# A second buffer for x: the next batch is loaded in step one and normalised in step five of six

### What is the reference?

```python
def _L0_conv_ref(x, sin, cos, mask, wq, bq, wk, bk, wv, bv, lepe_w, lepe_b, wo, bo):
    q = x @ wq.T + bq
    k = (x @ wk.T + bk) * scaling
    v = x @ wv.T + bv
    lepe = conv 5x5, depthwise (v, lepe_w) + lepe_b
    # 12 heads of 64 channels
    qr = qh * cos + rotate_every_two(qh) * sin
    kr = kh * cos + rotate_every_two(kh) * sin
    attn = softmax(einsum('bnld,bnmd->bnlm', qr, kr) + mask, axis=-1)     # L = 1024 positions
    out = einsum('bnlm,bnmd->bnld', attn, vr)                             # heads side by side
    return (out + lepe) @ wo.T + bo

# _gn: mean and variance over 32 groups of 24 channels and all positions
return x + _L0_conv_ref(_gn(x), ...)
```

### What was edited?

x gets two buffers: `xin` in float32, where it is loaded and scaled, and `xn` with the two fp16 parts, which the projections read. Both x loads go to step one (slots 4 and 5) and the single channel tiles' loads for the statistics are gone, as these read `xin`. Means, averages, scaling and split go to step five; its projections (`SHARE_PRE`) end at slot 15. Step six has projections from slot 0 (`SHARE_LAST`), with a wait for each split tile. To make room, the fp16 parts of k and q lie in `kq_swap`, and the inverse row sums go straight to the output tile. The output stage begins with five sixths of its first two tiles, and the next batch's first score no longer waits for the last two evictions, which its second score waits for. The stores of the result and of the split weights are issued by ScalarE and SyncE in place of GpSimd.

```diff
-LATE = 7
...
+FREE_OEV = 3
...
 SHARE = (9, 9, 9, 9, 9, 9, 6, 6, 6, 9, 5, 4, 4, 6, 0, 0, 4, 4, 0)
-SHARE_LAST = (0,) * LATE + (6,) * 12
-GROUP_END = {sum(SHARE[:i + 1]) // UNITS - 1: i for i in range(SLOTS) if SHARE[i] and sum(SHARE[:i + 1]) % UNITS == 0}
+SHARE_PRE = (9, 9, 9, 9, 9, 9, 6, 6, 6, 9, 5, 4, 4, 7, 4, 3, 0, 0, 0)
+SHARE_LAST = (6, 6, 6, 6, 6, 6, 4, 4, 4, 6, 3, 3, 3, 6, 3, 6, 6, 6, 0)
+
+
+def group_ends(share):
+    done = [sum(share[:i + 1]) for i in range(SLOTS)]
+    return {done[i] // UNITS - 1: i for i in range(SLOTS) if share[i] and done[i] % UNITS == 0}
...
-GROUP_END_LAST = {a: LATE + 3 * a + 2 for a in range(4)}
...
-        self.xraw = sb("xraw", [P, NT, L], FP32)
-        self.xn = self.xraw[:].bitcast(FP16).rearrange("p c (r l) -> p c r l", r=2)
+        self.xin = sb("xin", [P, NT, L], FP32)
+        self.xn = sb("xn", [P, NT, 2, L], FP16)
...
-        self.gavg = self.kq[:].rearrange("p a l -> p (a l)")[:, 0:3 * 3 * P].rearrange("p (k o) -> p k o", k=3)
-        self.tmp = [self.kq_swap[:, 0, :], self.kq_swap[:, 1, :], self.v_sb[:]]
+        self.gavg = self.kq_swap[:].rearrange("p a l -> p (a l)")[:, 0:3 * 3 * P].rearrange("p (k o) -> p k o", k=3)
...
     def load(self, sp, xt, q, n):
-        sp.dma_start(self.xraw[:, 3 * n:3 * n + 3, :], xt[q, :, 3 * n:3 * n + 3, :]).then_inc(self.x_in[n], 16)
-
-    def stats(self, dve, c, src):
-
+        sp.dma_start(self.xin[:, 3 * n:3 * n + 3, :], xt[q, :, 3 * n:3 * n + 3, :]).then_inc(self.x_in[n], 16)
+
+    def stats(self, dve, c):
         for h in range(2):
-            self.nc.vector.bn_stats(self.bn[:, c, h, :], src[:, h * HALF:(h + 1) * HALF]).then_inc(self.bn_ok, 1)
+            self.nc.vector.bn_stats(self.bn[:, c, h, :], self.xin[:, c, h * HALF:(h + 1) * HALF]).then_inc(self.bn_ok, 1)
...
             pool.wait_ge(self.aff_ok, q + 1)
         if c % 3 == 0:
             pool.wait_ge(self.x_in[c // 3], q * 16 + 16)
-        if c >= 3:
-            pool.wait_ge(self.xlo_ok, q * NT + (c - 2))
-        if c == 0 or c >= 3:
             pool.sem_inc(self.gate, 1)
-        self.nc.gpsimd.tensor_scalar(self.tmp[c % 3], self.xraw[:, c, :], self.rstd[:, c:c + 1],
+        self.nc.gpsimd.tensor_scalar(self.xin[:, c, :], self.xin[:, c, :], self.rstd[:, c:c + 1],
                                      self.shift[:, c:c + 1], ALU.mult, ALU.add).then_inc(self.xaff_ok, 1)
     def high(self, act, q, c):
         act.wait_ge(self.xaff_ok, q * NT + (c + 1))
-        self.nc.scalar.activation(self.xn[:, c, 0, :], self.tmp[c % 3], ACT.Copy).then_inc(self.xhi_ok, 1)
+        self.nc.scalar.activation(self.xn[:, c, 0, :], self.xin[:, c, :], ACT.Copy).then_inc(self.xhi_ok, 1)
     def low(self, dve, q, c):
         dve.wait_ge(self.xhi_ok, q * NT + (c + 1))
-        self.nc.vector.tensor_tensor(self.xn[:, c, 1, :], self.tmp[c % 3], self.xn[:, c, 0, :],
+        self.nc.vector.tensor_tensor(self.xn[:, c, 1, :], self.xin[:, c, :], self.xn[:, c, 0, :],
                                      ALU.subtract).then_inc(self.xlo_ok, 1)
...
+            for j in range(NT):
+                sp.wait_ge(w_lo, j + 1)
+                sp.dma_start(w_scr[j], wsplit[:, j]).then_inc(w_out, 16)
+                if j < 2:
+                    sp.dma_start(w_scr[NT + j], wsplit[:, j]).then_inc(w_out, 16)
+            sp.wait_ge(w_out, 16 * (NT + 2))
         @block.gpsimd
         def _(pool):
-            for j in range(NT):
-                if j == 2:
-                    for c in range(NT):
-                        g.apply(pool, 0, c)
-                pool.wait_ge(w_lo, j + 1)
-                pool.dma_start(w_scr[j], wsplit[:, j]).then_inc(w_out, 16)
-                if j < 2:
-                    pool.dma_start(w_scr[NT + j], wsplit[:, j]).then_inc(w_out, 16)
-            pool.wait_ge(w_out, 16 * (NT + 2))
+            for c in range(NT):
+                g.apply(pool, 0, c)
...
-        kq_hi = sb("kq_hi", [P, 2, L], fp16)
-        kq_lo = sb("kq_lo", [P, 2, L], fp16)
+        kq_split = kq_swap[:].bitcast(fp16).rearrange("p n (r l) -> p n r l", r=2)
+        kq_hi, kq_lo = kq_split[:, :, 0, :], kq_split[:, :, 1, :]
...
-        inv_sb = sb("inv_sb", [P, GQ], fp32)
...
+        g.mean_ps, g.var_ps = pv[:, 0, 0:NT], pv[:, 0, NT:2 * NT]
...
             with eng.Fori(0, B) as b:
-                step(b * NT, b, 0, 1, True, False)
-                with eng.Fori(1, NT - 1) as j:
-                    step(b * NT + j, b, j, j + 1, False, False)
-                step(b * NT + (NT - 1), b, NT - 1, 0, False, True)
+                step(b * NT, b, 0, 1, "first")
+                with eng.Fori(1, NT - 2) as j:
+                    step(b * NT + j, b, j, j + 1, "")
+                step(b * NT + (NT - 2), b, NT - 2, NT - 1, "pre")
+                step(b * NT + (NT - 1), b, NT - 1, 0, "last")
...
+                if not (isinstance(p, int) and p == 0):
+                    sp.wait_ge(s_kstack, p * 128)
+                    sp.sem_inc(s_gate, 1)
+                    sp.wait_ge(s_qstack, p * 64)
+                    sp.sem_inc(s_gate, 1)
                 sp.wait_ge(s_pev, p * 6 + (2 * n + 2))
                 for o in range(2):
                     sp.dma_start(kq_swap[o:P:2, n, :], kq[1 - o:P:2, n, :]).then_inc(s_swap[n], 16)
...
                 for i in range(NQ):
                     sp.wait_ge(s_min, t * NQ + max(i - NMASK + 1, 0) + FREE)
                     sp.dma_start(mask_sb[:, i % NMASK, :], mask[j * 2 + i % 2, i // 2]).then_inc(s_mask[i % NMASK], 16)
-                    if first and i == 4:
-                        sp.wait_ge(s_res, b * 2 * NT + FREE)
-                        sp.dma_start(x_tile(x_res), xt[b + 1, :, 0, :]).then_inc(s_xs[0], 16)
-                        sp.wait_ge(s_stored, b * 2 * NT + FREE)
-                        sp.dma_start(x_tile(out_sb), xt[b + 1, :, NT - 1, :]).then_inc(s_xs[1], 16)
-                    elif i == 4 and not last:
-                        sp.wait_ge(g.bn_ok, (b + 1) * 2 * NT + j * 2 + 2)
-                        sp.dma_start(x_tile(x_res), xt[b + 1, :, j, :]).then_inc(s_xs[0], 16)
-                    if last and i == 0:
+                    if first and i in (4, 5):
+                        sp.wait_ge(g.xlo_ok, (b + 1) * NT)
+                        g.load(sp, xt, b + 1, i - 4)
+                    if pre and i == 1:
+                        sp.wait_ge(s_kstack, t * 128 + 128)
+                        sp.sem_inc(s_gate, 1)
+                        sp.wait_ge(s_qstack, t * 64 + 64)
                         g.load_gavg(sp, gavg_in)
-                    if last and i in (3, 4):
-                        sp.wait_ge(s_proj, t * 6 + 6)
-                        g.load(sp, xt, b + 1, i - 3)
                     if i == 3:
                         sp.wait_ge(s_proj, t * 6 + 6)
                         sp.dma_start(w_sb[:, 2], w_scr[jn, :, 2]).then_inc(s_wv, 16)
-                    if i == (14 if last else 5):
+                    if i == (7 if last else 5):
+                        if pre:
+                            sp.wait_ge(g.var_ok, b + 2)
+                            sp.sem_inc(s_gate, 1)
                         swap(t + 1, 0)
                     if i == 10 and not last:
                         swap(t + 1, 1)
                         weights_kq(t + 1, j + 2)
                 if last:
-                    sp.wait_ge(g.bn_ok, (b + 2) * 2 * NT)
+                    sp.wait_ge(s_res, b * 2 * NT + FREE)
...
                 for k in range(1, POOL_TAPS + 1):
-                    if last and k == 2:
-                        for c in range(NT):
+                    if pre:
+                        for c in {6: (0,), 7: (1,), 8: (2,), 9: (3,), 11: (4,), 12: (5,)}.get(k, ()):
                             g.apply(pool, b + 1, c)
                     for n in range(2):
-                        if k == (10 if last else 5 + 5 * n) and not (last and n == 1):
+                        if k == (8 if last else 5 + 5 * n) and not (last and n == 1):
                             rotate_sin(t + 1, n)
...
                 def inverse_out(g):
                     act.wait_ge(s_pv, t * NG + (g + 1) + FREE)
-                    nc.scalar.activation(inv_sb[:], pv[:, 1, :], ACT.Copy).then_inc(s_inv, 1)
+                    if g == 0:
+                        act.wait_ge(s_otlo, t + FREE)
+                    nc.scalar.activation(attended_of(j)[:, g * GQ:(g + 1) * GQ], pv[:, 1, :], ACT.Copy).then_inc(s_inv, 1)
...
-                ends = GROUP_END_LAST if last else GROUP_END
+                ends = group_ends(SHARE_LAST if last else SHARE_PRE if pre else SHARE)
...
                     for n in range(1 if last else 2):
-                        if i == (18 if last else 9 + 5 * n):
+                        if i == (11 if last else 9 + 5 * n):
                             rotated_high(t + 1, n)
                     if i == 2 and not first:
                         output_high(t - 1, j - 1)
                     if i < 2:
                         tap_products(i)
```

(157 more changed lines are left out.)

18 lines of the change are left out of this document (4 added, 14 removed).

### What does the profiler show before the change?

How to read it: one execution, slowest core, us unless ns; L and a number is a source line. 1 busy time by engine, 2 the same in 40 slices (tenths; PEclk the granted TensorE clock), 3 DMA queues, 4 the chain that set the end, 5 groups by cost and what they waited for, 6 DMA issues and landing times.

```text
span 4140.4 us, 75237 instructions
## 1 busy us (share of the span) xinstructions
PE 3871.4 (94%) x24632; PEld 2257.3 (55%) x24632; DVE 3160.7 (76%) x3300; ACT 2962.0 (72%) x3947; POOL 2245.6 (54%) x972
## 2 busy tenths in 40 slices
PE   3999999999999999999899998999999999999998
PEld 1555545555455554555545555555545555555554
DVE  4788848888488884988758886688866888578883
ACT  3787848788487874888757876578756878478783
POOL 2565635655365663656535665456554666456553
PEclk9999999999999999999999999999999999999999
DMA  7555545555455545555455554555635555355553
GB/s 271 193 172 182 185 139 188 169 177 190 145 174 177 179 162 169 178 174 172 167 170 172 183 174 154 176 183 171 197 131 176 184 174 203 122 193 172 181 186 110
DMA packets 223008, 721.89 MB, mean 174 GB/s; under 512 B 31168, under 2 KB 31424, under 8 KB 218560
## 3 DMA queue, kind: packets, MB, share of 16 engines
q1 hardware_dynamic: 213952, 684.41, 50.5%
q0 software_dynamic: 8832, 34.61, 2.1%
HBM read 555.84 MB, written 34.60 MB: 143 GB/s over the span
## 4 chain that ended last, share of the span: by engine, by line
PE 65%; issue 10%; DMA 6%; ACT 6%; DVE 6%; POOL 4%; DVEq 0%; SPq 0%; ACTq 0%; POOLq 0%
PE pj L704 22%; PE ps L739 11%; PE pv L757 11%; PE pt L747 10%; PE ps L813 9%; DMA mask_sb<-mask_in 6%; POOL dw_all L544 4%; DVE kq L836 3%; ACT p_turned L610 2%; DVE ps L914 2%; PE pv L765 1%; PE ps L716 1%; ACT kq_hi L582 1%; ACT prob L643 1%; DVE neg_max L914 1%
## 5 line engine op out<-in xcount | busy, mean ns | idle before, releaser
L544 POOL TENSOR_TENSOR dw_all<-dw_all,tap 128x1024 f32<-128x1024 f32 x576 | 1443.7, 2506 | 890.2 <-ACT tap L624 879.9
L704 PE MATMUL pj<-xraw,w_sb 128*128 128x512 f16 x5292 | 1278.2, 382 | 56.8 <-DMA w_sb<-w_scr 40.3
L914 DVE CUSTOM_DVE_ANT_0 ps<-ps,mask_sb 128x1024 f32<-128x1024 f32 x768 | 940.3, 1224 | 367.7 <-PE ps L739 314.9
L880 DVE SCALAR_TENSOR_TENSOR dw<-v_pad,dw_cols,dw 128x1024 f32<-128x1024 f32 x480 | 1080.0, 2250 | 1.7
L610 ACT ACTIVATE p_turned<-pt 128x1024 f32<-128x1024 f32 x768 | 785.9, 1023 | 305.9 <-PE pt L747 304.2
L643 ACT ACTIVATE prob<-ps,neg_max 128x1024 f32<-128x1024 f32 x768 | 855.3, 1114 | 200.5 <-DVE neg_max L914 199.6
L747 PE MATMUL pt<-ident,prob 128*128 128x128 f32 x6144 | 810.0, 276 | 92.5 <-ACT p_turned L610 92.5
L747 PEld LDWEIGHTS pt<-ident,prob 128*128 128x128 f32 x6144 | 725.7, 143 | 258.7 <-issue 124.9
L704 PEld LDWEIGHTS pj<-xraw,w_sb 128*128 128x128 f16 x5292 | 489.1, 98 | 645.4 <-issue 155.7
L757 PE MATMUL pv<-p_turned,v_nat 128*64 128x256 f32 x6144 | 780.3, 391 | 28.6 <-ACT p_turned L610 28.6
L624 ACT ACTIVATE tap<-v_pad,dw_cols 128x1024 f32<-128x1024 f32 x672 | 788.2, 1174 | 22.1 <-POOL dw_all L544 21.1
(11 more groups left out here) (70 smaller groups left out, 2767.7 us busy)
## 6 DMA issues: line engine op xcount, KB each, us to landing
mask_sb<-mask_in SPq DMA_DIRECT2D x768, 512.0 KB, 3.3
kq_swap<-kq SPq DMA_DIRECT2D x196, 256.0 KB, 2.4
w_sb<-w_scr SPq DMA_DIRECT2D x50, 768.0 KB, 4.4
xraw<-xt_in SPq DMA_DIRECT2D x18, 1536.0 KB, 8.8
k_hihi<-kq_hi SPq DMA_DIRECT2D x196, 128.0 KB, 2.3
k_lolo<-kq_lo SPq DMA_DIRECT2D x196, 128.0 KB, 2.4
x_res<-xt_in SPq DMA_DIRECT2D x96, 256.0 KB, 2.9
out_t<-out_sb POOLq DMA_DIRECT2D x96, 256.0 KB, 3.0
```

Source lines behind the costliest of these rows:

```text
L544: nc.gpsimd.tensor_tensor(dw_all[:], tap[:, 0] if k == 1 else dw_all[:], dw[:] if k == DW_AT else tap[:, n % 2], ALU.add).then_inc(s_add, 1)
L704: mm = nc.tensor.matmul(pj[:], w_sb[:, n, k, s, :], xn[:, k, m, h * HALF:(h + 1) * HALF], start=(y == 0), stop=(y == PER - 1))
L880: ins = nc.vector.scalar_tensor_tensor(image, src, dw_cols[:, w:w + 1], image, ALU.mult, ALU.add)
L914: nc.vector.tensor_tensor_reduce(out=ps[:, i % 2].rearrange("p a n -> p (a n)"), in0=ps[:, i % 2].rearrange("p a n -> p (a n)"), in1=mask_ ...
```

### How fast was the old version?

| what | value |
| --- | --- |
| time, median of 3 runs | 4145.11 us (4145.0 to 4145.99) |
| the profiled execution: its own time | 4142.06 us |
| its span | 4140.4 us |
| its granted TensorE clock, mean | 0.987 |
| TensorE matmuls busy | 3871.4 us (94%) |
| VectorE busy | 3160.7 us (76%) |
| ScalarE busy | 2962.0 us (72%) |
| GpSimd busy | 2245.6 us (54%) |
| projection matmuls (L704) | 1278.2 us, 382 ns each |

### What was predicted before the run?

TensorE bounds the kernel (94% busy); 13 us in step six plus 4 at the batch's end, less 4 and 3 coming back, leave 10 us a batch, 80 over eight: 4145 - 80 = 4065 us, 8 in 10 between 4030 and 4105.

### Did it help?

The edit cost 0.53% of the run time.

The changed kernel takes 4164.52 us (median of 4 runs, 4162.99 to 4169.78), against 4145.06 us before: the ratio is 1.0053, with a 95% interval of 1.0038 to 1.0068. It is slower by half a per cent, where 4065 us was forecast.

A forecast was written before the change was run, and what follows sets the result against it.

The forecast's parts named there:

- The gain that was forecast for step six: Step six, first seven slots without projections and at half clock: some 13 us of a batch can go.
- what comes back: Tail of step five and masks of step one: 4 us and 3 us return, leaving 10 of 17 us a batch.
- the split in step five's tail: Six fp16 copies and six subtractions there delay the last transposed evictions and the values' copy: 4 us a batch.
- late masks: Step one: two x loads, over 8 us, stand before its masks with one mask of lead: 3 us a batch.
- a gain of 4 us at the batch's end: Next batch's first score: the later wait on the last eviction wins back the 3.00 us gap plus a little clock.
- The prediction's way to end slower: Step five's tail holds step six's first scores over 5 us, clock halves, late masks likewise: over 20 us a batch; slower 0.06.

### Why was the prediction wrong?

**The main cause.** The gain that was forecast for step six is there, about 13 us a batch, but the change gives it all back and more, mostly in waits that it makes itself. Two of them, shown by experiment, carry three quarters of the miss (10.7 of 13.8 us a batch, beyond what was forecast for them). First, a rotation product in the wrong slot of step six: with VectorE's sum and the two halves of the split that follow it two slots later, and nothing else changed, the kernel takes 4113.0 us in place of 4164.5, and the change turns from 0.5% slower to 0.8% faster than before (ratio 0.992). Second, the fp16 split in the tail of step five: a kernel that leaves out its six copies and six subtractions, and so projects from the first batch's x, takes 4099.8 us. With both it is 4051.5 us (ratio 0.9767).

**Where the gain would come from was right.** Step six without projections in its first slots, and at half clock there, was the place to win: it went from 90.8 to 81.9 us. With both losses removed it is 70.7 us, 20.1 less than before; of these, about 4 us are the averages, which only moved to step five, and 1.1 us are transposes that moved behind the first output matmuls. The whole period is then 492.3 us, 10.5 less than before; with the 2.5 us that are lost at the batch's end (below) the gain is 13.0 us, where 13 were forecast.

**The step that failed: what comes back.** The prediction set 4 us a batch for the split in step five's tail and 3 us for late masks, and had no term for the rotation, which the change moves from slots 16 to 19 of step six to slots 9 to 12. It also counted a gain of 4 us at the batch's end, which is a loss. The first two terms are measured by the kernels above, the last two are read from the timelines:

| term, us a batch | predicted | measured |
| --- | --- | --- |
| step six's rotation stall | none | 6.0 |
| the split: tail of five, start of six | 4 | 8.7 |
| masks behind the x loads | 3 | 0 |
| end of the batch and step one | a gain of 4 | a loss of 2.5 |

Against the forecast these are 6.0 + 4.7 - 3 + 6.5 = 14.2 us a batch; the forecast was 10 us shorter and the measured period is 3.8 us longer, a miss of 13.8. Eight times that is 110 us, and the measured time is 99.5 us above the forecast: most of the difference is luck, as the changed kernel ends 4.1 us behind its last output matmul and the kernel before 12.9, which the forecast did not count. The prediction's way to end slower named 4170 us, near the 4164.5 measured, but over 20 us a batch for the split's hold on step six and for late masks; the split cost 8.7 and the masks nothing, and the rotation was not in it.

**The rotation.** The prediction looked at what VectorE and ScalarE have to do, but not at the order in which VectorE takes it. Here is VectorE in the kernel after, in the middle of step six; the row minimum (L930) frees the exponential, and so the next score:

```profile
1533.70 1.22 DVE L930 CUSTOM_DVE_ANT_0 ps<-ps,mask_sb 128x1024 f32<-128x1024 f32 x1
1534.84 0.13 DVE L930 DVE_READ_ACCUMULATOR2_ANT neg_max<- 128x1 f32 x1
1539.44 3.28 DVE L856 TENSOR_TENSOR kq<-kq,kq_swap 128x1024 f32<-128x1024 f32 x1 [4.47 <-POOL kq_swap L520]
1542.64 1.22 DVE L930 CUSTOM_DVE_ANT_0 ps<-ps,mask_sb 128x1024 f32<-128x1024 f32 x1
```

VectorE stands for 4.47 us before the sum, since GpSimd's sine product comes late. GpSimd does it behind a tap (one product of the convolution) that itself came late from ScalarE, and its next addition then runs beside the sum:

```profile
1534.65 2.35 POOL L549 TENSOR_TENSOR dw_all<-dw_all,tap 128x1024 f32<-128x1024 f32 x1 [1.95 <-ACT tap L622]
1536.96 2.37 POOL L520 TENSOR_TENSOR kq_swap<-kq_swap,sin_sb 128x1024 f32<-128x1024 f32 x1
1539.28 2.36 POOL L549 TENSOR_TENSOR dw_all<-dw_all,tap 128x1024 f32<-128x1024 f32 x1
```

The sum takes 3.28 us there; the shortest of its kind in this kernel took 1.22. From one row minimum to the next are 1542.64 - 1533.70 = 8.9 us, where a slot of these is about 4. ScalarE then waits 5.39 us for it:

```profile
1543.96 1.11 ACT L641 ACTIVATE prob<-ps,neg_max 128x1024 f32<-128x1024 f32 x1 [5.39 <-DVE neg_max L930]
```

TensorE waits 1.65 + 1.95 = 3.6 us, and the rest of the 6.0 fits the clock, which was granted at 0.50 behind the waits. This stall is in each batch (1.33 to 1.65 and 1.95 us). Before the change the sum had no wait in front of it and stood in slot 17, behind the step's last row minimum, so it could not delay one:

```profile
1548.46 1.72 DVE L841 TENSOR_TENSOR kq<-kq,kq_swap 128x1024 f32<-128x1024 f32 x1
```

**The split.** The mechanism was named, but its size was half of what was measured, and the weight was put on the wrong engine. Each ScalarE copy takes 1.0 us (1.1 estimated), and they do delay the last evictions (TensorE idles 2.01, 1.59 and 3.06 us in the tail, 1.70 and 0.33 before). But leaving out the copies alone gained nothing (4168.5 us), and leaving out the subtractions alone gave 5.2 us a batch (4119.2 us). VectorE is the last one there. Its first four subtractions, asked for one by one, and what follows:

```profile
1487.91 1.22 DVE L217 TENSOR_TENSOR xn<-xin,xn 128x1024 f16<-128x1024 f32 x1
1489.05 3.38 DVE L217 TENSOR_TENSOR xn<-xin,xn 128x1024 f16<-128x1024 f32 x1
1492.35 3.38 DVE L217 TENSOR_TENSOR xn<-xin,xn 128x1024 f16<-128x1024 f32 x1
1495.65 1.21 DVE L217 TENSOR_TENSOR xn<-xin,xn 128x1024 f16<-128x1024 f32 x1
1496.79 0.41 DVE L907 TENSOR_TENSOR o_split<-pv,o_split 128x256 f32<-128x256 f32 x1
1497.12 2.34 DVE L217 TENSOR_TENSOR xn<-xin,xn 128x1024 f16<-128x1024 f32 x2
1499.39 0.68 DVE L865 COPY v_nat<-ps 128x512 f32<-128x512 f32 x1
```

All six subtractions stand ahead of the copy of the values that the second score needs. Four of them take 1.2 us each, and two take 3.38. (The timeline merges the first four to one line of 8.95 us; the mean of 2.24 us that comes of it hides this.) GpSimd's last two additions run beside the two long ones and are longer too (2.94 and 3.16 us, 2.34 otherwise):

```profile
1484.27 2.34 POOL L549 TENSOR_TENSOR dw_all<-dw_all,tap 128x1024 f32<-128x1024 f32 x1 [4.01 <-ACT tap L622]
1488.40 2.94 POOL L549 TENSOR_TENSOR dw_all<-dw_all,tap 128x1024 f32<-128x1024 f32 x1 [1.80 <-ACT tap L622]
1491.49 3.16 POOL L549 TENSOR_TENSOR dw_all<-dw_all,dw 128x1024 f32<-128x1024 f32 x1
```

The Trainium skill, page "SBUF — State Buffer", section "Who interferes with whom", says that a VectorE instruction with two SBUF inputs and a GpSimd instruction that reads SBUF contend for a shared port pair; the trace agrees in that both take longer only where they meet, though no run here took GpSimd's additions away. The rows look like turns taken, not like shared speed: the additions end at 1491.34 and 1494.65, and the subtractions that began inside them end 1.09 and 1.08 us later, about one subtraction's length. Two meetings cost VectorE 2 x (3.38 - 1.22) = 4.3 us, an estimate from these rows. So a rival to the split's mere size is where it meets GpSimd; no run moved the one away from the other.

**The masks.** The two x loads of 1.6 MB each, which were to hold up the masks of step one, cost TensorE nothing. The masks do come late: over the kernel VectorE's row minimum waits 46.3 us for them in 21 places, against 2.6 us in 3 before. But TensorE is not held: its slots of step one are 3.68 us from 1636.78 to 1647.82 us, as in an ordinary step. Below are the loads' line in the trace of x's tile, the two row minima that waited for a late mask, and a window of 10 us in which the loads land, columns as before:

```profile
L141 SPq DMA_DIRECT2D xin<-xt_in x2: 342/342/343, 1635.1 to 1639.9; - x2
...
1645.71 1.23 DVE L930 CUSTOM_DVE_ANT_0 ps<-ps,mask_sb 128x1024 f32<-128x1024 f32 x1 [1.42 <-DMA mask_sb<-mask_in]
1652.09 1.23 DVE L930 CUSTOM_DVE_ANT_0 ps<-ps,mask_sb 128x1024 f32<-128x1024 f32 x1 [2.98 <-DMA mask_sb<-mask_in]
```

```profile
1640.00:1650.00 10.00, 10.00 (x61) 6.04 (x61) 6.39 (x8) 8.53 (x13) 2.41 (x2) 1.00 0.95 359
```

TensorE is busy for 10.00 of the 10 us, with the DMA engines at 0.95.

**The end of the batch.** The forecast was that a first score that no longer waits for the last evictions wins 4 us. The gap before it did go (2.7 to 0.2 us), but it was not the end of the wait: the third score needs the first exponential, and waits 2.01 us for it, with slow matmuls behind. TensorE starts sooner and waits later. Step one is 77.4 us, 4.1 longer than before, the output stage 0.9 longer (the values' transposes now stand in it), the gap 2.5 shorter: a loss of 2.5 us. About 0.9 us of it are not at the start of step one but behind its last score, as the timelines of both kernels show; their reason was not looked for.

Two engines come late to the first exponential. ScalarE must load the table for it, before the change at 1615.18 us, 2.81 us behind the end of the last output matmul, and after it at 1628.47 us, 5.42 behind:

```profile
1615.18 1.28 ACT L569 ACT_TABLE_LOAD   x1 [2.08 <-issue]
...
1628.47 1.28 ACT L564 ACT_TABLE_LOAD   x1 [4.39 <-issue]
```

VectorE stands for 2.39 us between its last sum and its next instruction at this turn of the loop (2.9 on average, 2.3 before the change), and its first row minimum ends 0.2 to 1.0 us before ScalarE is ready. In the changed kernel the exponential waits for ScalarE in six of the seven turns; in a kernel that leaves out ScalarE's last store of each batch it waits for VectorE in six of seven, starts no sooner on average (6.9 us behind the last output matmul in both, 6.0 before the change), and the time is 4161.3 us, 0.5 us a batch less. So the store alone is not the reason. Why both engines take longer over the turn than before was not tried and stays open.

### What carries over to other kernels?

Before work is moved to another slot, look at the engine that does it and at its order: an instruction that waits for another engine holds up everything behind it, and if the row minimum of the softmax is behind it, TensorE pays, with interest where its clock falls. When a copy and a subtraction are put in front of what the next stage needs first, take them out one by one on a chip; the one whose wait the profile names is not always the later one. Look at single instructions too: a merged line's mean of 2.24 us hid 1.2 us and 3.4 us, and the long ones were those beside another engine's work. A gap at a stage's start is only won if the whole chain to the next wait is shorter, not just its first link.

### What was not expected of the hardware?

- TensorE lost its clock behind short waits. In the middle of step six two waits of 1.65 and 1.95 us, with 1.0 us of matmuls between, were followed by 0.50 of the clock (1548 to 1552 us); without the subtractions, 32 matmuls took 6.23 us in place of 3.67 behind waits of 2.03, 1.59 and 3.07 us.
- The same subtraction took 3.38 us on VectorE where it began inside a GpSimd addition, and 1.2 us elsewhere. The rotation's sum shows the same: it began at 1539.44 inside a GpSimd addition that ended at 1541.64, and ended 1.08 us later.
- With the stores issued from ScalarE the kernel ended sooner behind its last one. Before, the last store left GpSimd at 4130.25 us (4129.71 + 0.54) and the span ended at 4140.4, 10.2 us later; after, ScalarE's last stores were issued by 4160.75 (4158.97 + 1.78) and the span ended at 4162.9, 2.2 us later. These 8.0 us are why the span grew by 22.5 us and not by eight times 3.8 = 30.4 us.
- Two loads of 1.6 MB, landing in 8.0 and 9.5 us, in front of masks with one tile of lead, were followed by waits of 1.42 and 2.98 us of VectorE for a mask, and TensorE was not held up.
